# The order of TensorE's two halves of gates in the step of a recurrent kernel

## What was changed

TensorE does slices 0 and 2 of the first half, then waits for the other half of h, does slices 1 and 3 of the first half, and then all four slices of the second half. Before, slice 0 of the second half (16 matmuls) stood ahead of the wait for the other half of h. The number of matmuls and their data are the same; the order in which the second half adds its slices is too.

```diff
                         pe.wait_ge(s_h[0], steps)
                         recur(sums[0], 0, h_in, (0, 2))
 
-                        pe.wait_ge(s_seeded, pe.snap(steps * C))
-                        recur(sums[1], 1, h_in, (0,))
-
                         pe.wait_ge(s_h[1], steps)
                         recur(sums[0], 0, h_in, (1, 3)).then_inc(s_rec[0], 1)
-                        recur(sums[1], 1, h_in, (2, 1, 3)).then_inc(s_rec[1], 1)
+
+                        pe.wait_ge(s_seeded, pe.snap(steps * C))
+                        recur(sums[1], 1, h_in, (0, 2, 1, 3)).then_inc(s_rec[1], 1)
                         if u == 2 and parts & XT:
```

## What the kernel has to compute

```python
xW = jnp.einsum('ntd,dg->ntg', x, Wx) + b
def step(carry, xw_t):
    prev_h, prev_c = carry
    a = xw_t + prev_h @ Wh          # 8 x 2048
    i = jax.nn.sigmoid(a[:, :Hd])
    f = jax.nn.sigmoid(a[:, Hd:2 * Hd])
    o = jax.nn.sigmoid(a[:, 2 * Hd:3 * Hd])
    g = jnp.tanh(a[:, 3 * Hd:])
    next_c = f * prev_c + i * g
    next_h = o * jnp.tanh(next_c)
    return (next_h, next_c), next_h
out = x + hs                         # hs: next_h of every step
```

## Baseline

| what | us |
|---|---|
| median of 3 runs (lowest, highest) | 2183.69 (2163.89, 2188.74) |
| profiled execution | 2175.32 |
| its span | 2173.3 |
| PE (TensorE matmul) busy | 1455.4 (67%) |
| DVE (VectorE) busy | 1352.0 (62%) |
| ACT (ScalarE) busy | 981.6 (45%) |
| L379, the 65536 matmuls of the steps, busy | 1025.8 |
| idle of PE before L379, most of it ended by VectorE's low part of h (L756) | 585.5 |
| L719, 1024 sums of VectorE, busy | 252.9 |

### Its profile

One profiled execution on the slowest core, in us unless ns is written; L12 is line 12 of the kernel. 1 busy time (PEld: TensorE's weight loads), 2 busy tenths in 40 slices (PEclk: granted clock), 3 DMA queues, 4 the chain that ended last, 5 costly groups with the idle time before them and its releaser, 6 DMA issues.

```text
span 2173.3 us, 159811 instructions
## 1 busy us (share of the span) xinstructions
PE 1455.4 (67%) x67707; PEld 1121.0 (52%) x67707; DVE 1352.0 (62%) x7465; ACT 981.6 (45%) x3842; POOL 277.0 (13%) x227
## 2 busy tenths in 40 slices
PE   0142777777777777777777777777777777777754
PEld 0011555555555555555555555555555555555554
DVE  4621666666666666666666666666666666666665
ACT  0201445444545455444444454544444454444444
POOL 0311111011111110111111110111111111100000
PEclk9575999999999999999999999999999999999999
DMA  5433232323233323323232323232332323233200
GB/s 204 124 38 41 30 40 42 45 41 45 41 45 43 41 38 42 46 41 46 41 48 40 39 41 40 39 38 39 39 40 37 39 34 43 36 43 41 38 5 10
DMA packets 81850, 97.91 MB, mean 45 GB/s; under 512 B 4889, under 2 KB 70425, under 8 KB 80673
## 3 DMA queue, kind: packets, MB, share of 16 engines
q1 hardware_dynamic: 81824, 97.55, 30.1%
HBM read 22.04 MB, written 8.39 MB: 14 GB/s over the span
## 4 chain that ended last, share of the span: by engine, by line
PE 44%; DVE 32%; ACT 8%; issue 7%; DMA 4%; SPq 3%; POOL 1%; ACTq 0%; POOLq 0%; DVEq 0%
PE rec L379 44%; DVE summed L719 8%; ACT gates L542 8%; DVE turned L712 8%; DVE products L727 6%; DVE h_win L756 4%; DMA seeds<-b_raw 3%; SPq L239 2%; DVE h_win L749 2%; DVE gates L735 2%; DVE h_now L750 2%; DMA seeds<-in_L_cond_Wh_dram 1%; POOL b_raw L314 1%; SPq L250 1%; DVE wx_lo L603 0%
## 5 line engine op out<-in xcount | busy, mean ns | idle before, releaser
L379 PE MATMUL rec<-wh_parts,h_win 128*32 128x128 f16 x65536 | 1025.8, 221 | 585.5 <-DVE h_win L756 542.8
L379 PEld LDWEIGHTS rec<-wh_parts,h_win 128*32 128x32 f16 x65536 | 949.6, 98 | 733.7 <-ACT rec L512 649.1
L712 DVE STREAM_TRANSPOSE turned<-rec 128x128 f32<-128x128 f32 x1024 | 323.3, 316 | 439.5 <-PE rec L379 404.1
L542 ACT ACTIVATE gates<-summed 128x64 f32<-128x64 f32 x1024 | 262.4, 256 | 490.0 <-DVE summed L719 477.0
L556 ACT ACTIVATE h_hist<-h_win 128x64 f16 x512 | 249.1, 487 | 343.6 <-DVE h_win L756 312.2
L314 POOL TENSOR_TENSOR b_raw<-b_raw,bias_rows 128x512 f32<-128x512 f32 x128 | 166.7, 1302 | 1675.4 <-ACT b_raw L509 1597.0
L727 DVE SCALAR_TENSOR_TENSOR products<-gates 128x48 f32<-128x48 f32 x1024 | 234.6, 229 | 132.8 <-ACT gates L542 121.3
L548 ACT ACTIVATE tanh_c<-gates 128x16 f32<-128x16 f32 x1024 | 211.9, 207 | 146.0 <-DVE gates L735 146.0
L512 ACT ACTIVATE rec<-seeds 128x128 f32 (+1 forms) x1026 | 273.6, 267 | 0.0
L719 DVE TENSOR_TENSOR summed<-turned 128x64 f32<-128x64 f32 x1024 | 252.9, 247 | 17.6 <-DVE turned L712 0.2
L749 DVE TENSOR_TENSOR h_win<-products,tanh_c 128x16 f16<-128x16 f32 x1024 | 175.2, 171 | 76.9 <-ACT tanh_c L548 76.9
(11 more groups left out here) (105 smaller groups left out, 458.1 us busy)
## 6 DMA issues: line engine op xcount, KB each, us to landing
seeds<-b_raw SPq DMA_DIRECT2D x512, 128.0 KB
x_rows<-in_x_dram SPq DMA_DIRECT2D x32, 256.0 KB
out_dram<-out_rows SPq DMA_DIRECT2D x32, 256.0 KB
seeds<-in_L_cond_Wx_dram SPq DMA_DIRECT2D x4, 1024.0 KB, 7.9
wh_parts<-in_x_dram SPq DMA_DIRECT2D x16, 256.0 KB
seeds<-in_L_cond_Wh_dram SPq DMA_DIRECT2D x4, 1024.0 KB, 23.5
b_raw<-in_L_cond_b_dram SPq DMA_DIRECT2D x1, 1024.0 KB, 19.9
h_rows<-in_cond_dram SPq DMA_DIRECT2D x1, 16.0 KB
```

What stands on the lines that cost most here:

```text
L379: m = nc.tensor.matmul(to[j * ROWS:(j + 1) * ROWS, :].rearrange("p (g f) -> p g f", g=GATES), window(win, k, q), by_gate(w)[:, k, :, q * C ...
L542: nc.scalar.activation(gates[cut][:, 0:GATES * GC], summed[cut][:, :], ACT.Tanh, scale=unit_reg).then_inc(s_gates, 1)
L712: nc.vector.transpose(turned[u % 2][:, cut * GATES:(cut + 1) * GATES, :], rec[cut][:, 0:HALF].rearrange("p (g f) -> p g f", g=GATES)).then ...
```

## Timing with the edit

The changed kernel takes 2224.98 us (median of 4 runs, 2216.8 to 2228.73), the kernel before 2186.22 us (median of 4). So the change makes the kernel slower, by 39 us between the medians and by 28 to 59 us over the interval. The profiled execution took 2228.73 us, its span is 2226.6 us.

A forecast was written before the change was run, and what follows sets the result against it. TensorE's 128 matmuls and the chain behind the gates' second half were taken to bound each of 512 steps. 384 x 0.17 + 128 x 0.12 = 81 us on 2184 gave 2265; predicted 2262 us, between 2235 and 2285.

The forecast's parts named there:

- That the change takes away the filler and makes the kernel slower: TensorE, mid-step: 16 second-half matmuls no longer fill the wait for h's other half; slower by over 1% given chance 0.94.
- That the end of the second half's sums sets the next step: VectorE's fixed order: the next h waits for the last sum, so its 0.17 us delay passes to the next step.
- the prediction had 0.05: First half's sums ready after the 64th matmul, about 1001.95, instead of after the 80th, 1002.00: 0.05 us earlier.
- That the pause is 0.17 us: TensorE mid-step: 32 matmuls issued by 1001.34, restart at 1001.51, 0.14 us after h's end: idle 0.17 us per step.
- the forecast's sum: Whole kernel: 384 x 0.17 + 128 x 0.12 = 81 us added to 2184 us, giving 2265 us.
- That one step of four would be 0.12 us longer: Steps where a slow 0.43 us first-half sum holds VectorE past TensorE's end: 0.12 us longer in 128 steps.
- 0.04 us of slack: Slow-sum step: TensorE ends at 1010.17, VectorE's turn is at 1010.26; after 0.05 us usual delay, some 0.04 us remains.
- The rival in the prediction: Each step really waits for the first half's sums, 0.05 us earlier: 26 us less, 2158 us; faster by over 1% given 0.02.

The follow-up runs named there:

- run 512: Not a label of a run: part of "a path that is run 512 times", once in each of the kernel's 512 steps; it has no measured time.

## Afterwards

### Why the prediction was wrong

**The main cause of the measured outcome.** TensorE pauses for 0.093 us in the middle of each of the 512 steps, because the first half of the gates now has only 32 matmuls to do until VectorE has written the other half of h. The 16 that filled this time come behind it. In three steps of four the next step starts as much later: 3.745 us instead of 3.650. With eight of the sixteen matmuls put back ahead of the wait (0.111 us of work) the kernel took 0.9988 (0.995 to 1.0026) of the time before; with four (0.056 us) 12.5 to 16.5 us more than before; with none 39 us more. The fourth kind of step is only 0.003 us longer.

**That the change takes away the filler and makes the kernel slower: right.** So was that nothing else becomes slower (the 96 matmuls behind the pause take 1.304 us, before 1.307). That the end of the second half's sums sets the next step held in three steps of four: there the first half is turned 0.13 us sooner (the prediction had 0.05), and nothing is gained by it. In the fourth it did not hold, as said below.

**That the pause is 0.17 us: this term was mis-sized; it is 0.093 us.** The prediction read 0.14 us from VectorE's end of h (the hidden state, in two halves) to the first matmul at the start of a step, and took the same for the restart in the middle of it. The medians of the trace are 0.147 us at the start, and 0.054 us in the middle (h ends at 0.483, matmul 33 starts at 0.537 us). The two places don't wait alike. The first matmul of a step waits for two semaphores, and the program then has a semaphore instruction of its own ahead, which lasts 51 ns; the matmul in the middle waits for one. With a second, long-satisfied wait put in the middle, the same instruction appeared there, the first matmul behind the wait (the 33rd) started 0.092 us later, and the kernel took 2256.87 us, 81 us over the kernel before. So the pause was priced for another program, in which the middle has two waits. That its 81 us equal the forecast's sum is in part luck, as only 70 of them come from the longer steps. The Trainium skill (Perfetto Trace Analysis, Identifying Dependency Chains) notes that an instruction that waits for several engines may have such semaphore instructions inserted ahead of it, and the trace agrees: there are 511 of them at the start of steps and, with the second wait, 512 more in the middle. The instruction carries the wait for h, and the weight load behind it the other wait; no run shows what the opposite would cost.

**That one step of four would be 0.12 us longer: wrong; it is 0.003 us longer** (3.857, before 3.854). This is the step in which VectorE's sum of the first half is slow. The prediction let the slow sum delay only VectorE's turn of the second half, and so left TensorE 0.04 us of slack; it also took the sum as 0.43 us long wherever it starts. Both were wrong. The sum's end is fixed: it comes 0.08 us behind the end of GpSimd's addition of the bias, 2.13 us behind the step's first matmul in both kernels, and the sum stretches from 0.43 to 0.56 us when it starts sooner. And what follows in the step waits for that end on another path, over ScalarE's tanh of the first half (2.17 to 2.42 us) to VectorE's products of the first half, which start at 2.45 us in both kernels. The turn of the second half started at 2.11 instead of 2.06 us and delayed nothing. In the kernel with two waits in the middle it started at 2.20 us, behind the end of the slow sum, and the step still took 3.857 us. There matmul 128 stood at 1.933 us, 0.18 us later than in the kernel before, so TensorE's slack in this step is not 0.04 but at least 0.18 us. An estimate gives 0.19 us: elsewhere VectorE needs 0.24 us from the start of the turn to the products, so the turn has until 2.21 us (2.45 - 0.24), and TensorE alone would let it start at 2.02 us. The rival in the prediction, that the step waits for the first half's sums, was thus true of this step, but nothing is gained, as their end does not move.

With GpSimd's addition cut to 16 of its 512 columns the sum took 0.23 us and this step differed by 0.097 us between the two orders, like the others. Sum and addition both read two operands from SBUF. The Trainium skill (SBUF — State Buffer, Who interferes with whom) says that a VectorE instruction with two SBUF inputs contends with a GpSimd instruction that reads SBUF, and that contention over the shared pair of ports is an exclusive lock; the trace agrees in that the sum, which starts in the midst of the addition, ends only behind it.

**The sum, with both terms as measured**, is 384 x 0.093 = 36 us, against 39 us between the medians (28 to 59 us by the interval of the ratio). The forecast of 81 us had 65 us for three steps of four and 15 us for the fourth. The spans of the two profiled executions differ by 53.3 us, which the trace takes apart: 36 us of pauses; 4 us by which the first step began later; some 7 us of more steps at a lower granted clock behind stretches in which TensorE idled for 2.8 to 2.9 us (21 such steps instead of 11; in one of them, in the kernel before, the granted clock was 0.59 of full speed); and one place where TensorE stood still in the midst of its matmuls for 4.68 us without a wait that the profile shows, about 6 us with what follows. The last three parts are of these two executions, and no run ties them to the change.

The row of that place, of the changed kernel:

```profile
1984.15 3.07 PE L379 MATMUL rec<-wh_parts,h_win 128*32 128x128 f16 x107 [4.68 <-issue]
```

### What to carry to other kernels

Work that stands ahead of a wait is worth the part of the wait that it covers and no more: here 8 matmuls of the 16 were enough, and the kernel with these 8 was as fast as the one with all 16 (0.995 to 1.0026). Before pricing a wait from a similar one elsewhere in the trace, compare how many semaphores each stands behind; a second one cost 0.092 us here on a path that is run 512 times. Where an instruction is much slower than its kind, look for what ends together with it: its end may be fixed rather than its length. Then follow which instruction waits for that end: here it was ScalarE's tanh, and the delay of another engine was hidden behind that path.

### What the runs showed that was not expected

- A wait for two semaphores in place of one cost TensorE 0.092 us (0.054 against 0.147 us from VectorE's end to the matmul), even though the second was satisfied long before. In each case seen here the wait that ended last, for h, was the one with the instruction of its own.
- A pause of 0.09 us on TensorE does not show as idle in its matmul line: busy time rose from 1025.8 to 1078.9 us instead. It shows in the windows of the weight loads, 0.02 us busy in 0.10.
- VectorE's sum of 0.23 us takes 0.43 to 0.56 us beside GpSimd's addition and ends 0.08 us behind it, wherever it starts between 1.57 and 1.70 us behind the step's first matmul.
- In the step with that slow sum, TensorE's 128 matmuls ended 0.18 us later in the kernel with two waits, and the time of the step stayed within 0.003 us.
